# Half of the one-hot matrices of a pair step made by ScalarE instead of VectorE, in a graph layer on one Trainium2 core

## What was changed

In a pair step VectorE makes the one-hot matrices of the first four tiles only (`DVE_HOTS = 4`). ScalarE makes the other four: for each it computes the absolute difference between the row's place and the lane numbers (Abs with the place as a bias per partition, into the new tile `apart`), and then one Relu of one minus that over all four (128 x 512), which is 1 where the difference is 0 and 0 elsewhere, since both are whole numbers. It reads the lanes from `lanes` in SBUF. `act_hot` tells TensorE of it, which waits for it ahead of the fifth product. ScalarE now waits in each step for the step's rows (`back`), for its own Relu of the step before, and for its own four Abs.

```
@@ the step on ScalarE, behind its read-back
+                act.wait_ge(back_sem[k], 16 * (STEP_ROUND[c] + r + 1))
+                if isinstance(S, int) and S == 0:
+                    act.wait_ge(pool_set, 26)
+                    act.wait_ge(self_saved, 16)
+                if not isinstance(S, int) or S > 0:
+                    act.wait_ge(act_hot, S)
+                tags = back_g[:, k, :].rearrange("p (u r) -> p u r", r=ROW)
+                for u in range(DVE_HOTS, GT):
+                    v = u - DVE_HOTS
+                    act.activation(apart[:, v * P:(v + 1) * P], lanes[:, :], ACT.Abs, bias=tags[:, u, PLACE:PLACE + 1],
+                                   scale=-1.0).then_inc(apart_done, 1)
+                act.wait_ge(apart_done, (S + 1) * (GT - DVE_HOTS))
+                u0 = hot_buffer(k) * GT
+                act.activation(hots[:, u0 + DVE_HOTS:u0 + GT, :].rearrange("p u n -> p (u n)"), apart[:, :], ACT.Relu,
+                               bias=1.0, scale=-1.0).then_inc(act_hot, 1)
@@ the step on TensorE
                     if u == 0:
                         pe.wait_ge(dve_hot, S + 1)
+                    if u == DVE_HOTS:
+                        pe.wait_ge(act_hot, S + 1)
                     if u == GT // 2:
                         if k + 1 < RG:
@@ the step on VectorE
-                shape, u0 = [P, GT, P], hot_buffer(k) * GT
+                shape, u0 = [P, DVE_HOTS, P], hot_buffer(k) * GT
                 tags = back_g[:, k, :].rearrange("p (u r) -> p u r", r=ROW)
-                dve.tensor_tensor(hots[:, u0:u0 + GT, :],
+                dve.tensor_tensor(hots[:, u0:u0 + DVE_HOTS, :],
```

More of the change, by code:

```diff
@@ L74 @@
 PER_BANK = 3
+DVE_HOTS = 4
 NO_CHECK = "the table's entries are clamped on chip"
@@ L220, in gnn_kernel @@
         eps_col = sb("eps_col", [P, 1], F32)
+        apart = sb("apart", [P, (GT - DVE_HOTS) * P], BF16)
         rstd = sb("rstd", [P, WINDOWS], F32)
@@ L269, in gnn_kernel @@
             edge_dots place_hot_done window_hot_done chosen_done zed_done node_scores leaky_done prob_done tagged
-            dve_hot step_done rest_zero acc_done inv_done scaled_done scaledT_done scaledT_copied
+            dve_hot apart_done act_hot step_done rest_zero acc_done inv_done scaled_done scaledT_done scaledT_copied
             out_ready self_added result_done final_loaded stored""".split()
@@ L276, in gnn_kernel @@
          edge_dots, place_hot_done, window_hot_done, chosen_done, zed_done, node_scores, leaky_done, prob_done, tagged,
-         dve_hot, step_done, rest_zero, acc_done, inv_done, scaled_done, scaledT_done, scaledT_copied,
+         dve_hot, apart_done, act_hot, step_done, rest_zero, acc_done, inv_done, scaled_done, scaledT_done, scaledT_copied,
          out_ready, self_added, result_done, final_loaded, stored) = (sem(n) for n in names)
@@ L1033, in step @@
                 dve.wait_ge(back_sem[k], 16 * (STEP_ROUND[c] + r + 1))
-                shape, u0 = [P, GT, P], hot_buffer(k) * GT
+                shape, u0 = [P, DVE_HOTS, P], hot_buffer(k) * GT
                 tags = back_g[:, k, :].rearrange("p (u r) -> p u r", r=ROW)
-                dve.tensor_tensor(hots[:, u0:u0 + GT, :],
+                dve.tensor_tensor(hots[:, u0:u0 + DVE_HOTS, :],
                                   bank(CONSTS, LANES, P).rearrange("p (a n) -> p a n", a=1).to_broadcast(shape),
-                                  tags[:, :, PLACE:PLACE + 1].to_broadcast(shape),
+                                  tags[:, 0:DVE_HOTS, PLACE:PLACE + 1].to_broadcast(shape),
                                   ALU.is_equal).then_inc(dve_hot, 1)
```

## What the kernel has to compute

```
h = jnp.maximum(_layernorm(x, axis=-1), 0.0)
edge_h = jnp.concatenate([h[src], edge_embed], axis=1)
edge_m = jnp.einsum('ef,of->eo', edge_h, a)
edge_e = jnp.exp(-jax.nn.leaky_relu(edge_m @ a_2[0], negative_slope=0.2))
e_rowsum = jax.ops.segment_sum(edge_e, src, num_segments=n_nodes)
h_prime = jax.ops.segment_sum(edge_e[:, None] * edge_m, src, num_segments=n_nodes)
out = x + h_prime / e_rowsum[:, None]
```

## Where the time went without the edit

| | us |
|---|---|
| median of three timed runs | 1217.61 |
| the profiled execution's span | 1750.0 |
| VectorE busy | 927.9 |
| GpSimd busy | 761.5 |
| TensorE busy (matmuls) | 724.3 |
| ScalarE busy | 340.7 |
| `hots` on VectorE (L1037), 133 times | 161.9 |
| products of the pair steps (L736), 2128 matmuls | 410.5 |
| scatters on GpSimd (L505), 784 times | 754.9 |

### Profiler output for the unedited kernel

How to read it: one execution, slowest core, us unless ns; L and a number is a source line. 1 busy time by engine, 2 the same in 40 slices (tenths; PEclk the granted TensorE clock), 3 DMA queues, 4 the chain that set the end, 5 groups by cost and what they waited for, 6 DMA issues and landing times. The chain is left out here.

```text
span 1750.0 us, 21538 instructions
## 1 busy us (share of the span) xinstructions
PE 724.3 (41%) x5452; PEld 595.4 (34%) x5453; DVE 927.9 (53%) x2932; ACT 340.7 (19%) x1343; POOL 761.5 (44%) x814
## 2 busy tenths in 40 slices
PE   2610161104555016101265146565025547664977
PEld 2600040003444014000244134444024446443866
DVE  6538383335656846323344846554234467552787
ACT  4521102221121110212111111122111111120005
POOL 1055525555455351565555253455555451555000
PEclk9855575556666557555566557567556557666999
DMA  9687535365673330635675153573555433414765
GB/s 343 185 304 262 178 117 181 108 215 189 193 227 103 135 95 19 193 101 181 208 248 163 47 190 97 150 259 103 183 195 166 139 110 105 142 54 169 215 240 157
DMA packets 188554, 291.72 MB, mean 167 GB/s; under 512 B 19287, under 2 KB 125878, under 8 KB 188214
## 3 DMA queue, kind: packets, MB, share of 16 engines
q1 hardware_dynamic: 143940, 162.33, 30.1%
q10 hardware_dynamic: 19442, 75.36, 12.8%
q0 software_dynamic: 25088, 53.04, 8.7%
HBM read 159.04 MB, written 131.61 MB: 166 GB/s over the span
## 5 line engine op out<-in xcount | busy, mean ns | idle before, releaser
L505 POOL DMA_INDIRECT ordered_rows<-feed,dest x784 | 754.9, 963 | 842.1 <-issue 721.6
L736 PE MATMUL psum<-back,hots 128*128 128x129 f32 x2128 | 410.5, 344 | 215.7 <-issue 183.5
L736 PEld LDWEIGHTS psum<-back,hots 128*128 128x128 f32 x2128 | 352.0, 245 | 277.3 <-issue 275.7
L976 DVE TENSOR_TENSOR chosen<-psum,window_hot 128x400 f32<-128x400 f32 x98 | 55.9, 570 | 595.5 <-remote 568.2
L708 PE MATMUL psum<-score_parts,place_hot 128*128 128x50 bf16 x2352 | 109.4, 210 | 482.2 <-DVE place_hot L957 310.2
L708 PEld LDWEIGHTS psum<-score_parts,place_hot 128*128 128x128 bf16 x2352 | 98.9, 114 | 494.7 <-DVE place_hot L957 316.5
L578 ACT ACTIVATE feed<-leaky 128x8 f32<-128x8 f32 (+1 forms) x98 | 21.2, 216 | 1230.5 <-DVE leaky L989 578.9
L586 ACT ACTIVATE feed<-feed 128x128 f32<-128x128 f32 (+1 forms) x784 | 238.6, 387 | 0.0
L966 DVE SCALAR_TENSOR_TENSOR junk<-feed,psum 128x128 bf16<-128x128 f32 x784 | 169.9, 280 | 0.0
L1037 DVE TENSOR_TENSOR hots<-psum,back 128x1024 f32<-128x1024 f32 x133 | 161.9, 1217 | 4.1 <-DMA back<-ordered_rows 4.1
L1020 DVE TENSOR_TENSOR acc<-acc,psum 128x387 f32 (+1 forms) x133 | 73.7, 554 | 104.7 <-remote 76.3
(11 more groups left out here) (143 smaller groups left out, 416.0 us busy)
## 6 DMA issues: line engine op xcount, KB each, us to landing
ordered_rows<-empty SPq DMA_DIRECT2D x19, 3696.0 KB, 21.8
back<-ordered_rows ACTq DMA_DIRECT2D x133, 528.0 KB
feed<-in_edge_attr SPq DMA_DIRECT2D x97, 512.0 KB
place_rows<-places SPq DMA_DIRECT2D x98, 256.0 KB
ordered_rows<-feed,dest POOLq DMA_INDIRECT x784
self_part<-acc ACTq DMA_DIRECT2D x1, 3234.0 KB, 11.7
feed<-self_part SPq DMA_DIRECT2D x1, 3234.0 KB
out<-feed SPq DMA_DIRECT2D x6, 448.0 KB
```

The costliest lines, as they stand in the source:

```text
L505: pool.indirect_dma_start(out=ordered, out_offset=bass.IndirectOffsetOnAxis(ap=dest[:, n:n + 1], axis=0), in_=feed[:, n * ROW:(n + 1) * RO ...
L736: last = pe.matmul(psum[:, bass.ds(outs[u], FEAT + 1)], hots[:, hot_buffer(k) * GT + u, :], back[:, n:n + FEAT + 1], start=False, stop=u = ...
```

## On the chip

The edit saved 0.69% of the run time.

| | kernel before | kernel after |
|---|---|---|
| median of 5 runs each (the first three of before are those of its recorded median), us | 1217.61 (1216.38 to 1219.86) | 1208.23 (1205.43 to 1210.97) |
| ratio to before | 1 | 0.9931, 95% interval 0.9916 to 0.9947 |
| profiled execution: time, span | span 1750.0; taken anew (`before_again`): 1213.41, 1211.6 | 1210.70, 1208.9 |

The ratio makes 8.4 us less (6.5 to 10.2), where 5.1 were forecast. The time lies in the range and on the forecast's side, but that is in part luck: the sum came near it by errors of opposite sign.

The account below looks back on a forecast made before the run. GpSimd's scatters were taken to bound the timed run, one-hot matrices counting only behind them. Terms -5.9 (chunk 4), three zeros and +0.8 (its first step) made -5.1 us: 1212.5 us, range 1203 to 1236.

Parts of the forecast that it names:

- Scatters carry the timed run: Whole run: GpSimd's 784 scatters, 990 us in all, set the time; one-hot matrices count only behind them, in the last chunk.
- the floor: Whole run: start 93, scatters 990, then last read-back, last chunk and output stage; 1166 us, the median 52 above.
- Chunk 3's 28 steps may start at 1012: Chunk 3: starts when scatters of groups 0 to 90 end, takes 64 us beside 71 us of scatters.
- body, 91 steps: 0: Steps before chunk 3: 49 us of VectorE work go beside scatters and ScalarE's part is hidden, so 0.
- Rival (c): VectorE is the bound after all; half of 49 us saved comes through: 1188 us (1175 to 1205), chance 0.07.
- Chunk 4, 11 x 0.54: Last chunk: VectorE paces 11 steps, cycle 3.51 to 2.97 us, 5.9 us less (bounds 0 and 7.0).
- ScalarE's step, 2.42 us: ScalarE's added work per step: four Abs 1.29, wide Relu 0.77, two self-waits 0.18 each; 2.08 to 2.83.
- Chunk 3: 0, with 3.6 kept: Chunk 3: ScalarE's 2.42 over TensorE's 2.29 adds 3.6 us, taken as 0 beside scatters, kept if not covered.
- Start of chunk 4: 0, with up to 2.4 kept: Read-backs issue some 2.4 us later behind ScalarE's last matrices; 0 where the last scatters gate them.
- rival (a): Tail: chunk 3 not covered, ScalarE paces it and delays read-backs; +0.9, 1218.5 us (1214 to 1221), chance 0.26.
- First step of chunk 4, +0.8: Chunk 4's first step: ScalarE's half ready 2.4 us after landing, 0.8 us on the path (0 to 1.5).
- Rival (b), GpSimd dry: Body: GpSimd gets groups 2.4 to 4.8 us later and runs dry; 1232 us (1221 to 1245), chance 0.25.

Follow-up runs that it names:

- before_again: The kernel before, unchanged, profiled a second time: one execution of 1213.41 us, span 1211.6.
- body01: Kernel before with the VectorE/ScalarE division in chunks 0 and 1 alone (56 steps): 1216.35 us, ratio 1.0001.
- twice01: Kernel before with VectorE's one-hot matrices of chunks 0 and 1 made twice: 1216.45 us, ratio 0.9994.
- late2: Kernel before with the division in chunk 2 alone (35 steps): 1209.37 us, ratio 0.9945.
- after_loads: Kernel after with SyncE's last loads issued one round of read-backs sooner: 1206.67 us, ratio 0.9916 to the kernel before.
- act_on_top: Kernel before, VectorE making all eight matrices, plus ScalarE's Abs and Relu into `apart`, TensorE waiting for them: 1219.46 us, ratio 1.0029.
- split24: Kernel after with the division in chunks 2 and 4 alone, chunk 3 left to VectorE: 1206.49 us, ratio 0.9906 to the kernel before.
- half_missing: Kernel after without ScalarE's part; tiles 4 to 7 multiplied with matrices of 0 to 3: 1203.73 us, ratio 0.9897 to the kernel before.

## Looking back

### Why the prediction was right in sign and off in its terms

**Scatters carry the timed run: right, up to 940.** `body01`, `twice01` and the three windows show it. Of the 52 us above the floor 27 are the two gaps in chunk 1's sort (15.76 and 10.80 before); the floor had its scatters without a gap from 93 on.

**"Chunk 3's 28 steps may start at 1012": wrong, and the step that failed.** I gave chunk 3 one gate, the scatters of group 90, and put it at 1012; they ended at 1050 in `before_again`, and were still not the last to come. Chunk 3 also stands behind the last 21 steps of chunk 2, the last of which starts at 1054, and behind the last groups on VectorE, whose end at 1060.83 lets ScalarE go on to the read-backs. I counted VectorE's load over 1522 us (763 of them) and overlooked that after the last sort the load is not spread but comes in one piece, in which it is 66.42 of 70. So the term "body, 91 steps: 0" is short of 6.7 us in `late2`, and chunk 3 lies on the path before and after. Rival (c), VectorE as the bound, was right for some 70 of the 1212 us. A slip in reading beside it: the row at 1610.33 is the third step of chunk 3, whose first products are at 1591.26, and the row at 1674.45 opens the second step of chunk 4. The 64.1 us between them are 27 steps and not 28; undisturbed steps are 2.25 us apart, not 2.29.

**Chunk 4, 11 x 0.54: right to 0.3 us** (5.6 in the table), and 2.97 us to the hundredth. I wrote "0, if something else is late next" and named nothing. Late next are the last loads, whose issue hangs on the chunk's last read-back and came 1.46 us sooner where VectorE came 5.6 sooner: 2.9 us back. The view to ask was the output stage's first row of before: a wait of 0.63 us says that the cover is used up.

**ScalarE's step, 2.42 us: its own work was priced too dear.** Timeline of after, two steps at the start of chunk 4:

```profile
1132.05 1.28 ACT L631 ACTIVATE apart<-lanes,back 128x128 bf16<-128x128 bf16 x4 [3.33 <-DMA back<-ordered_rows]
...
1133.36 0.63 ACT L635 ACTIVATE hots<-apart 128x512 f32<-128x512 bf16 x1
...
1134.08 1.28 ACT L631 ACTIVATE apart<-lanes,back 128x128 bf16<-128x128 bf16 x4
...
1134.77 1.15 PE L755 MATMUL psum<-back,hots 128*128 128x129 f32 x8 [0.74 <-ACT hots L635]
```

The step is 2.03: four Abs 1.28 (forecast 1.29), the Relu 0.63 (0.77, inside its bounds), the two self-waits 0.03 and 0.09 (0.18 each). The Relu has constants for bias and scale, and for that form the Trainium skill, "ScalarE: Activation LUTs", section "What ACT_TABLE_LOAD costs", gives 186 ns and 0.833 ns an element; an estimate from it is 612 ns for 512 elements. The rows have 630, and 736 for 640 elements. Setting the page's pointer form beside the rows I had missed that the wide Relu has no pointer.

**Chunk 3: 0, with 3.6 kept.** The 2.03 us of ScalarE's step are under TensorE's 2.25, yet by the trace chunk 3 is 1 to 3 us longer. The step of 2.03 is free of one wait that stands in chunk 3: ScalarE goes on only when TensorE has ended a step, which frees the buffer of the next read-back. After:

```profile
1077.11 0.63 ACT L635 ACTIVATE hots<-apart 128x512 f32<-128x512 bf16 x1
1077.54 0.33 PE L744 MATMUL psum<-zeros 1*128 1x387 bf16 x1
1077.78 0.34 ACTq L600 DMA_DIRECT2D back<-ordered_rows  x1
...
1079.53 0.63 ACT L635 ACTIVATE hots<-apart 128x512 f32<-128x512 bf16 x1
1079.79 0.33 PE L744 MATMUL psum<-zeros 1*128 1x387 bf16 x1
```

TensorE begins a step at 1077.54, the read-back goes out 0.24 us later, and the half for the next step is ready at 1080.16: 2.62 us, where the next step begins after 2.25. So it comes 0.37 us into that step, still ahead of the fifth product at 1.26, and the two Relus are 2.42 us apart. TensorE's steps of 2.4 to 2.6 us instead of 2.25 stand mostly beside such late halves. From TensorE's third step of the chunk to its last, 25 steps, the traces have 58.55 us in after and in `after_loads` and 58.27 in `act_on_top`, where no matrix comes from ScalarE but TensorE still waits on its semaphore; without ScalarE's part they have 56.98 (`before_again`), 56.99 (`late2`) and 57.26 (`split24`). So in chunk 3 the change costs 1.3 to 1.6 us in the traces. The rest of the 3.0 is in the second step. For that, the granted clock of TensorE at the chunk's start, windows of the kernel before and of after:

```profile
1060.00:1064.00 4.00, 0.50 (x1) 0.10 (x1) 1.31 (x4) 2.74 (x11) 3.09 (x4) 0.64 0.50 132
1064.00:1068.00 4.00, 1.35 (x6) 1.35 (x7) 2.28 (x3) 0.00 (x0) 3.07 (x4) 0.50 1.01 390
1068.00:1072.00 4.00, 4.00 (x21) 3.44 (x21) 1.95 (x3) 0.00 (x0) 3.09 (x4) 0.58 1.02 403
```

```profile
1060.00:1064.00 4.00, 1.99 (x8) 1.79 (x8) 1.85 (x3) 2.70 (x8) 3.09 (x4) 0.50 1.00 357
1064.00:1068.00 4.00, 3.92 (x16) 3.27 (x16) 1.16 (x2) 2.24 (x7) 3.09 (x4) 0.50 1.03 395
1068.00:1072.00 4.00, 4.00 (x23) 3.43 (x22) 1.16 (x2) 1.73 (x6) 3.09 (x4) 0.63 1.03 406
```

In both the clock is at its lower level, 1.2 GHz (0.50), when the first products of chunk 3 run, behind a stretch in which TensorE had little to do (busy 0.50 us of the first window before). In after it stays there for one step more: the second step is 4.17 us for 2.66, half of the 3.0. In `after_loads`, with the same instructions in chunk 3, that step is 2.25. So this half is not shown to be the change's; one execution of each was profiled.

**Start of chunk 4: 0, with up to 2.4 kept.** It is 1.1 (4.7 for 3.6). The last scatters clearly gate it only in `half_missing`; in after ScalarE's order does, which issues the read-backs behind its last Relu of chunk 3, as rival (a) had it. After, then before:

```profile
1128.09 0.63 ACT L635 ACTIVATE hots<-apart 128x512 f32<-128x512 bf16 x1
1128.38 3.07 ACTq L600 DMA_DIRECT2D back<-ordered_rows  x6
```

```profile
1128.23 14.09 ACTq L598 DMA_DIRECT2D back<-ordered_rows  x10
```

Both issue at 1128.3, though VectorE and TensorE have come to the end of chunk 3 1.1 us sooner in after: last products from 1129.18 on there, and from 1130.29 before.

**First step of chunk 4, +0.8: there, but smaller.** TensorE waits 0.74 us for ScalarE's half (the row above), yet the first two steps take 6.42 us for 6.27, so 0.15 more than before, with two halves of `hots` less on VectorE.

**Rival (b), GpSimd dry: absent.** Two gaps, 16.39 and 10.04 us, for 15.76 and 10.80 before. **Rival (a):** its mechanism exists, at 3.5 us (`act_on_top`) against the 12.5 that VectorE's half gains, and part of it sits at the end of chunk 2, where the rival did not look.

The sum with the measured terms, from single changes: chunk 2 -6.7, chunk 4 and what hangs on it -2.9, chunk 3 and its end the remainder, +1.2 by this count and +3.0 by `split24`. The two counts differ by less than their intervals. What lengthens TensorE's single steps in chunk 3 stays open. The idle time beside them is put down to "issue" (0.25 us before the step at 1082.36), which would fit the load of the next step's addresses that now stands behind `act_hot`, but no run here took that order apart from ScalarE's work.

### What to carry to other kernels

A resource that carries the run carries it only as long as its queue is full: find the last wait for it (here at 940 of 1212 us) and make a separate count behind it, with the engine that is busiest in that stretch. Work that is deferred past a serial phase (the last sort) comes out as one piece, in which an average load of half says nothing. And when a stage at the end gets shorter, look at the first row of the next: a wait of 0.63 us for a transfer whose issue does not move with the work (1.46 us sooner for 5.6) takes back most of the gain.

### What the chip showed that was not expected

- One profiled execution took 1750.0 us and another of the same program 1211.6; the difference sits in waits that the trace can't place (568.2 us). Its proportions misled in detail (29 dry starts, none of which is in the other), not in durations: `hots`, additions and scatters are the same in both to 0.01 us.
- 64 us more work on the busiest engine changed the time by nothing that can be measured (0.9994), and neither did 28 us less (899.2 for 927.2 busy, `body01`, 1.0001).
- Four Abs of 128 elements, 389 ns each by their rows, take 1.28 us together: they start 0.30 us apart.
